# The gates of a log-space recurrent mixer by Sigmoid in place of Exp and Ln

## What was changed

The chain takes log-free forms of both gates: f = sigmoid(−diff) by one Sigmoid in place of Exp, Ln, Exp; and g = relu + sigmoid(min(h_pre, 0)) by one Sigmoid in place of Exp, Ln, a subtraction, Exp. The value for g is written over the evacuated exp(−f) of the chunk, after its Ln; so the first evacuation by ScalarE into that buffer, two chunks on, waits for VectorE's addition (`g_dvs`).

```diff
+            ga_g = [("sDV", g_dvs[e - 2])] if (j == 0 and
+                                               (e - 2) in g_dvs) else []
             p.on("scalar", evac_act,
-                 wait=[("sMM", mm_gate)], inc=("sAC", 1))
+                 wait=[("sMM", mm_gate)] + ga_g, inc=("sAC", 1))
...
+    g_dvs = {}
...
-            p.on("scalar", lambda E, A=A, MN=MN: E.activation(
-                A, MN, AF.Exp), wait=w0, inc=("sAC", 1))
-        for e in es:
-            A, B, BH1, BH2, RL, MN = arrs(e)
-            p.on("scalar", lambda E, A=A, B=B: E.activation(
-                B, A, AF.Ln, bias=1.0), inc=("sAC", 1))
-            t_ac[e] = p.cnt["sAC"]
-        for e in es:
-            A, B, BH1, BH2, RL, MN = arrs(e)
-            p.on("vector", lambda E, A=A, B=B, MN=MN: E.tensor_tensor(
-                A, MN, B, ALU.subtract),
-                wait=[("sAC", t_ac[e])], inc=("sDV", 1))
-            t_dv[e] = p.cnt["sDV"]
-        for e in es:
-            A, B, BH1, BH2, RL, MN = arrs(e)
-            p.on("scalar", lambda E, A=A, B=B: E.activation(
-                B, A, AF.Exp), wait=[("sDV", t_dv[e])], inc=("sAC", 1))
-            t_ac[e] = p.cnt["sAC"]
-        for e in es:
-            A, B, BH1, BH2, RL, MN = arrs(e)
             p.on("scalar", lambda E, A=A, BH2=BH2: E.activation(
-                A, BH2, AF.Ln, bias=1.0), inc=("sAC", 1))
-        for e in es:
-            A, B, BH1, BH2, RL, MN = arrs(e)
-            p.on("vector", lambda E, B=B, RL=RL: E.tensor_tensor(
-                RL, RL, B, ALU.add),
-                wait=[("sAC", t_ac[e])], inc=("sDV", 1))
-            t_dv[e] = p.cnt["sDV"]
+                A, BH2, AF.Ln, bias=1.0), wait=w0, inc=("sAC", 1))
         for e in es:
             A, B, BH1, BH2, RL, MN = arrs(e)
             p.on("scalar", lambda E, B=B, BH1=BH1: E.activation(
-                B, BH1, AF.Ln, bias=1.0),
-                wait=[("sDV", t_dv[e])], inc=("sAC", 1))
+                B, BH1, AF.Ln, bias=1.0), inc=("sAC", 1))
             t_ac[e] = p.cnt["sAC"]
...
-            p.on("scalar", lambda E, A=A, B=B: E.activation(
-                B, A, AF.Exp), wait=[("sDV", t_dv[e])], inc=("sAC", 1))
+            p.on("scalar", lambda E, BH1=BH1, MN=MN: E.activation(
+                BH1, MN, AF.Sigmoid), inc=("sAC", 1))
+            t_ac[e] = p.cnt["sAC"]
         for e in es:
             A, B, BH1, BH2, RL, MN = arrs(e)
             p.on("scalar", lambda E, A=A, B=B: E.activation(
-                A, B, AF.Ln, bias=1.0), inc=("sAC", 1))
+                B, A, AF.Sigmoid, scale=-1.0),
+                wait=[("sDV", t_dv[e])], inc=("sAC", 1))
+            t_dv[e] = p.cnt["sAC"]
         for e in es:
             A, B, BH1, BH2, RL, MN = arrs(e)
-            p.on("scalar", lambda E, A=A, B=B: E.activation(
-                B, A, AF.Exp, scale=-1.0), inc=("sAC", 1))
-            t_ac[e] = p.cnt["sAC"]
+            p.on("vector", lambda E, BH1=BH1, RL=RL: E.tensor_tensor(
+                RL, RL, BH1, ALU.add),
+                wait=[("sAC", t_ac[e])], inc=("sDV", 1))
+            g_dvs[e] = p.cnt["sDV"]
         for e in es:
             A, B, BH1, BH2, RL, MN = arrs(e)
             p.on("vector", lambda E, A=A, B=B: E.tensor_scalar(
                 A, B, -1.0, 1.0, ALU.mult, ALU.add),
-                wait=[("sAC", t_ac[e])], inc=("sDV", 1))
+                wait=[("sAC", t_dv[e])], inc=("sDV", 1))
```

## The computation

```python
h = _layernorm(x) * (1 + ca) + sa
f_pre = einsum('bld,ed->ble', h, W_f) + b_f     # likewise i_pre, h_pre
diff = softplus(-f_pre) - softplus(-i_pre)
log_f = -softplus(diff)
log_i = -softplus(-diff)
log_tilde_h = where(h_pre >= 0, log(relu(h_pre) + 0.5), -softplus(-h_pre))
log_values = concatenate([NEG_BIG, log_i + log_tilde_h])
a_star = cumsum(log_f)                          # padded by one zero
log_h = a_star + cumlogsumexp(log_values - a_star)
x = x + ga * exp(log_h)[:, 1:]
# then layernorm, and a feed-forward layer 1024 -> 4096 -> 1024 with
# ternary weights and 8-bit activations, added to x as well
```

## Where the time went without the edit

| | before |
|---|---|
| time, median of 2 runs | 2702.18 us (2697.51 to 2706.86) |
| profiled execution, its own time | 2699.02 us |
| span of its slowest core | 2697.4 us |
| busy: TensorE / VectorE / ScalarE | 934.2 / 1431.1 / 579.9 us |
| function table loads on ScalarE | 3 |
| granted TensorE clock, mean of the core | 0.68 |

### One profiled run, no edit

How to read it: one execution, slowest core, us unless ns; L and a number is a source line. 1 busy time by engine, 2 the same in 40 slices (tenths; PEclk the granted TensorE clock), 3 DMA queues, 4 the chain that set the end, 5 groups by cost and what they waited for, 6 DMA issues and landing times.

```text
span 2697.4 us, 14949 instructions; the slowest of 8 cores (2678.4 to 2697.4 us)
## 1 busy us (share of the span) xinstructions
PE 934.2 (35%) x3428; PEld 338.1 (13%) x3428; DVE 1431.1 (53%) x1188; ACT 579.9 (21%) x476; POOL 192.1 (7%) x180
## 2 busy tenths in 40 slices
PE   0773424453541210008777401011010110164744
PEld 0110001121210000003333200000000000021211
DVE  1010042435245357886666674999999999601011
ACT  0213322524415412102222201211212212000000
POOL 0000000000100000003222110000000000000000
PEclk9895566776765655559989855555565555587978
DMA  6764201010100000003332382121121221275965
GB/s 200 277 227 186 109 0 47 24 47 2 45 24 11 21 0 0 0 2 108 110 109 95 130 262 76 39 78 55 62 78 39 78 78 39 80 262 199 313 219 204
DMA packets 71847, 265.46 MB, mean 98 GB/s; under 512 B 7632, under 2 KB 8016, under 8 KB 64336
## 3 DMA queue, kind: packets, MB, share of 16 engines
q1 hardware_dynamic: 36896, 155.20, 16.9%
q0 software_dynamic: 18304, 67.12, 6.9%
q10 hardware_dynamic: 16560, 42.19, 4.7%
HBM read 214.15 MB, written 50.33 MB: 98 GB/s over the span
## 4 chain that ended last, share of the span: by engine, by line
DVE 48%; DMA 17%; PE 13%; ACT 10%; issue 8%; DVEq 2%; POOL 1%; ACTq 1%; SPq 0%; POOLq 0%
DVE X L100 20%; DVE Hh L100 12%; DVE SC L100 8%; PE PB L734 6%; DMA M<-w2qsp 4%; DMA SC<-w2T 3%; ACT SC L100 3%; PE PB L1351 3%; ACT X L100 2%; DVE M L100 2%; DMA out_img<-SC 2%; DMA RB<-w2qsp 2%; DMA SC<-xT 2%; ACT Hh L100 2%; DMA WSTG<-w2T 1%
## 5 line engine op out<-in xcount | busy, mean ns | idle before, releaser
L100 DVE TENSOR_TENSOR SC<-PB,BS 128x512 f32<-128x512 f32 x160 | 110.7, 692 | 316.3 <-PE PB L1351 238.3
L734 PE MATMUL PB<-Hh,WSB 128*128 128x512 bf16 x768 | 191.9, 417 | 243.6 <-POOLq L56 132.3
L100 DVE TENSOR_TENSOR X<-X 128x2048 bf16<-128x2048 bf16 (+1 forms) x120 | 206.8, 1723 | 15.1 <-PE PB L527 1.9
L1071 PE MATMUL PB<-Hh,W1Q 128*128 128x512 bf16 x512 | 124.8, 407 | 225.2 <-POOLq L56 193.0
L100 ACT ACTIVATE X<-X 128x4096 bf16<-128x4096 bf16 (+1 forms) x24 | 73.2, 3048 | 372.2 <-DVEq L56 371.2
L1311 PE MATMUL PB<-Hh,M 128*128 128x512 bf16 x128 | 46.0, 538 | 306.7 <-DVEq L56 306.7
L100 DVE TENSOR_SCALAR X<-X 128x2048 bf16<-128x2048 bf16 (+1 forms) x145 | 139.0, 959 | 24.2 <-DVE Hh L100 4.9
L1311 PE MATMUL PB<-X,RB 128*128 128x512 bf16 x128 | 46.5, 543 | 280.7 <-DVEq L56 280.7
L1351 PE MATMUL PB<-X,M 128*128 128x512 bf16 x384 | 96.6, 400 | 126.2 <-DMA M<-w2qsp 122.9
L100 ACT ACTIVATE X<-SC,CPF 128x512 bf16<-128x512 f32 x128 | 92.4, 722 | 215.9 <-DVEq L56 213.7
L1071 PE MATMUL PB<-Hh,RB 128*128 128x512 bf16 x512 | 120.5, 397 | 34.0 <-DVEq L56 34.0
(11 more groups left out here) (172 smaller groups left out, 1465.0 us busy)
## 6 DMA issues: line engine op xcount, KB each, us to landing
X<-h1qsp SPq DMA_DIRECT2D x96, 512.0 KB, 6.2
SC<-w1T POOLq DMA_DIRECT2D x32, 512.0 KB, 6.3
WSTG<-w1T SPq DMA_DIRECT2D x32, 512.0 KB, 3.4
h1sp<-X POOLq DMA_DIRECT2D x32, 512.0 KB, 3.0
WSTG<-wmodT SPq DMA_DIRECT2D x6, 2048.0 KB, 10.7
SC<-wmodT SPq DMA_DIRECT2D x12, 1024.0 KB, 9.1
SC<-w2T SPq DMA_DIRECT2D x12, 1024.0 KB, 7.9
M<-w2qsp ACTq DMA_DIRECT2D x48, 256.0 KB, 6.6
```

Source lines behind the costliest of these rows:

```text
L100: ins = f(*a, **k)
L734: E.matmul(PB[pp + gi][:, :], WSB[:, gi * 1024 + k * 128: gi * 1024 + (k + 1) * 128], ntile(Hh, k, j), start=(k == 0), stop=(k == KC - 1)),
L1071: E.matmul(PB[jp][:, :], w1q[hc % 4][:, k * 128:(k + 1) * 128], ntile(Hh, k, j), start=(k == 0), stop=(k == KC - 1)),
```

## Timing with the edit

The edit saved 2.6% of the run time.

| | before | after |
|---|---|---|
| time, median | 2702.41 us (10 runs) | 2630.96 us (2623.81 to 2645.48, 11 runs) |
| profiled execution's span, slowest core | 2697.4 us | 2628.2 us |
| busy: TensorE / VectorE / ScalarE | 934.2 / 1431.1 / 579.9 us | 928.9 / 1412.0 / 529.0 us |
| function table loads | 3 | 11 |

The ratio is 0.9736, with a 95% interval of 0.9716 to 0.9756: 71 us, or 2.6%, faster. A twelfth run after the change, at 2647.70 us, is on record and not in the median; with it the median would be 2631.07. A table load is the instruction with which ScalarE brings in the table of another function. ScalarE lost 32 passes of 1.91 us and gained 8 loads of 1.283 us: 61.12 − 10.26 = 50.86 us of busy time, and 50.9 are gone. The time fell by more than that.

A forecast was written before the change was run, and what follows sets the result against it. The prediction took one serial ScalarE-VectorE stretch per pair of channel chunks as the bound: 57.2 us falling to 39.0, 18.2 less, or 16.9 with Ln's load; 4 × 16.9 = 68 us off 2702.18 gives 2635 us, range 2618 to 2654.

The forecast's parts named there:

- a serial chain: Per pair of channel chunks, last evacuation to VectorE's second output: 57.2 us, predicted to fall to 39.0 while TensorE waits behind it.
- four Ln passes: ScalarE passes staying on the path per pair, about 2.12 us each with the gap before the next: 8.5 us.
- one table load: ScalarE's load of another function table, on the path once per pair: 1.28 us, the mean of the three existing loads.
- four sigmoids: ScalarE's gate passes staying on the path per pair: 8.5 us, with the new additions and the subtractions fitting beside them.
- the last 1 − f: The pair's second 1 − f with its hand-over, staying on the path behind the sigmoids: 1.3 us.
- VectorE's unchanged tail: VectorE's work behind the second 1 − f to the pair's second output, 528.61 to 548.02 us: 19.4 us, unchanged.
- a load between the evacuations' Exp and the chain's Ln: Possible separate table load for Ln at the chain's start: another 1.28 us lost per pair, leaving 16.9 saved.
- the load back to the evacuations' Exp: ScalarE's table load after the sigmoids, claimed to lie beside VectorE's tail.
- the prediction's own sum: Saving per pair without a separate load for Ln: path from 57.2 to 39.0 us, 18.2 less.
- The strongest objection: TensorE's matmuls behind chains stay at 0.43 us instead of 0.27, giving back about 69 us: near 2704 us; within 2%: 0.15.

## Looking back

### Why the prediction was right

The prediction was 2635 us, a range of 2618 to 2654, and faster by over 2% with a chance of 0.83. Measured: 2630.96 us, a ratio of 0.9736 (0.9716 to 0.9756).

- The main cause, as predicted: per pair of chunks a serial chain, from ScalarE's last evacuation to VectorE's last output, holds up TensorE, and it became shorter. It took 57.18 us before and 39.44 after for the first pair, and TensorE's wait behind it fell from 37.43 to 19.03 us; over four pairs 72.1 us of chain went. Runs show that its length is what counts: with eight more ScalarE passes per pair ahead of everything VectorE waits for, the kernel took 2704.77 us and the gain was gone; with eight passes of the same 1.91 us behind the gate sigmoids, beside VectorE's tail, it took 2634.14 us, with the same busy time of ScalarE (590.1 us) in both.
- The prediction added up what stays on that path: four Ln passes, one table load, four sigmoids, the last 1 − f, and VectorE's unchanged tail of 19.4. That gave 39.0 us; 39.2 to 39.4 were measured.
- One term was taken too large: 1.28 us per pair for a load between the evacuations' Exp and the chain's Ln. There is none: the load back to the evacuations' Exp, beside the tail, brings in a table that serves Ln too. The kernel before, with Exp and Ln in turn and three loads in all, already showed that there is such a table, but not that the load behind the sigmoids would bring it in. Without that term the prediction's own sum, 4 × 18.2 = 73 us, gives 2629 us.
- The strongest objection was that shorter idle times would leave TensorE's matmuls at the slow pace with which a batch begins, 0.43 us apiece throughout. It did not come true: the batch of 48 behind the first chain took 12.12 us, 0.25 apiece, and the granted clock between chains was 0.84 to 0.85 where it had been 0.79 to 0.82. That added 4.06 us to the gain instead of taking any. These few microseconds can't be put down to the shorter wait. In the run with the more passes at the head the three batches behind a chain took 13.04, 11.84 and 13.16 us, each after about 37 us of idle time; in the run with them beside the tail 12.13, 13.41 and 12.07 us, each after about 19. What sets them stays open.
- That 2635 lies within 4 us of 2630.96 is in part luck. In the profiled executions the four chains gave 72.1 us where 68 were forecast, and the stretches between them 4.06 where nothing was; against that stands a first chain that began 7.1 us later, on a start that varied from 480.54 to 491.30 us over the eight cores before; so the span fell by 69.2.
- Both gates carry it. With the Sigmoid for f alone the kernel took 2674.84 us, with the one for g alone 2670.55, beside 2706.03 for the kernel before on that chip. Their first chains are 7.66 and 7.95 us shorter; with both it is 17.74, which is 2.1 more than the sum. Table loads on the path are enough to account for that: f alone has one, g alone two, and both together share one, so two of 1.28 us are saved.

### What to carry to other kernels

Price a removed pass by the wait that ends last behind it, not by its busy time: eight passes of 1.91 us per pair made the kernel 70.6 us slower in one place than in the other, 2704.77 against 2634.14 us, and in the other cost nothing measurable (a ratio to the kernel before of 0.9732 with them, 0.9736 without). They were free there because they ended before VectorE's tail did: ScalarE's first evacuation behind them was done at 532.14 us, VectorE's second output at 533.76. When a function of another table comes in, put the calls of that function together, so that the load into it is paid once, and let the load back fall where another engine works; here one load stood on the path per pair and the other lay beside VectorE's tail. Two rewrites that need the same table can be worth more together than the sum of each alone; here it was 2.1 us in the first pair.

### What the runs showed of the hardware beyond that

The table load came after the wait of the pass that needs it and not inside it: with the Sigmoid for f alone ScalarE waited for VectorE, 0.61 us idle, and then loaded for 1.28 us before the sigmoid. The whole switch cost little more than the load: in the first pair after the change the pass before it ends at 504.40 + 1.91 = 506.31 us and the next begins at 507.81, 1.50 us later, where two passes without a load lie 0.21 us apart; so 1.29 us. The Trainium skill, "ScalarE: Activation LUTs", section "What ACT_TABLE_LOAD costs", gives 1283 ns for the load, which agrees with the 1283 ns of the rows, and about 2.66 us for a switch with its drain. This case's rows do not show that: the switch took 1.29 us here. Each pass already waits for the one before it; whether that is the reason, no run tests.
